# An earlier first normalisation, three batches loaded at the start, and another order of the first stack loads

### Which function is being tuned?

```python
h  = layernorm(x)                                        # per batch
h  = h + global_latent_attn(rmsnorm(h, norm1_w), ...)    # 16 heads, causal, keys from a latent of 64
h  = h + local_gqa_attn(rmsnorm(h, norm2_w), ...)        # 16 heads, causal, window of 64
x1 = x + layernorm(h)
f  = layernorm(x1)                                       # 2 of 8 experts per token
y  = sum over the two: comb * (silu(f @ w1[e]) * (f @ w3[e])) @ w2[e]
return x1 + layernorm(y)
```

### Which lines change?

VectorE computes the first batch's statistics before it waits for the constants, and normalises the batch before it scales the weights; TensorE's wait for the scaled weights moves from the setup to the first projection. The rows of batches 0, 1 and 2 are loaded at the start, each with a semaphore of its ring slot, and the later loads move up by one place. For item 0 the sync engine issues the stack loads of groups 0 and 1 as soon as the writes of the keys and of the first query part are issued, and only then the writes of the second query part, followed by the loads of groups 2 and 3.

```diff
-XLOADS = {-1: 2, 0: 3, 1: 4, 3: 5, 5: 6, 7: 7}
+XLOADS = {-1: 3, 0: 4, 1: 5, 5: 6, 7: 7}
...
-        x_in = sem("x_in")
+        x_in = [sem(f"x_in{n}") for n in range(HRING)]
...
             load_x(1)
+            load_x(2)
+
+            def restack_part(k, i):
+                r, n = k % 2, PARTS[i]
+                sp.wait_ge(hi_done, 3 * k + i + 1)
+                sp.wait_ge(*freed(("parts", k, n)))
+                for part in two:
...
-                        restack(k + 1)
-                        if k < 0:
-                            for g in range(KVH):
-                                load_stacks(0, g)
+                        if k >= 0:
+                            restack(k + 1)
+                        else:
+                            for i in range(len(PARTS)):
+                                restack_part(0, i)
+                                for g in range(2 * i - 2, 2 * i):
+                                    if g >= 0:
+                                        load_stacks(0, g)
...
-            pe.wait_ge(setup_v, 2)
...
             def project(k, t):
                 l, key = ITEMS[k][0], ("project", k, t)
+                if k == 0 and t == 0:
+                    pe.wait_ge(setup_v, 2)
...
+            norm_stats(0)
             dve.wait_ge(A["const_in"], 16)
...
             v.tensor_copy(downT[:, 1, :], PR[1][0:LAT, 0:P]).then_inc(setup_v, 1)
+            layer_norm_h(0)
             dve.wait_ge(nw_in, 32)
             dve.wait_ge(wts_in, 16 * 5)
...
-                    dve.wait_ge(x_in, 16 * (b + 1))
+                    dve.wait_ge(x_in[b % HRING], 16 * (b // HRING + 1))
...
-                        if s == at["norm"][0]:
+                        if s == at["norm"][0] and k + 2 > 0:
                             norm_stats(k + 2)
-                        if l == 0 and s == at["norm"][2]:
+                        if l == 0 and s == at["norm"][2] and k + 2 > 0:
                             layer_norm_h(b)
```

More of the change, by code:

```diff
@@ L440, in load_x @@
                 sp.dma_start(Hs[:, b % HRING, :, :], dram["x"][b * S:(b + 1) * S, :].rearrange("(t p) n -> p t n", p=P)
-                             ).then_inc(x_in, 16)
+                             ).then_inc(x_in[b % HRING], 16)
             load_x(0)
@@ L463, in _ @@
             load_x(1)
+            load_x(2)
[4 more added lines that the diff above has]
+                for part in two:
+                    if n < 2:
+                        sp.dma_start(q_stack[r][n, part].rearrange("d h s -> h d s"), hl_q[:, n, part, :].bitcast(F32)
+                                     ).then_inc(unstacked[n], 16)
+                    else:
+                        sp.dma_start(k_stack[r][:, part].rearrange("g d k s -> g d (k s)"),
+                                     hl_k[:, :, :].rearrange("p k s -> p (k s)").bitcast(F32)
+                                     ).then_inc(unstacked[n], 16)
             def restack(k):
@@ L471, in restack @@
                         sp.wait_ge(q_stacked[g], 16 * (k - 1))
[L472 to L482, removed]
+                for i in range(len(PARTS)):
+                    restack_part(k, i)
             def load_stacks(k, g):
@@ L935, in _ @@
             v.memset(eps_rms[:, :], EPS_RMS).then_inc(A["eps_set"], 1)
[L937 to L954, removed]
             ns = Steps(dve, norm_v, 1 << 20, 0)
@@ L991, in layer_norm_h @@
                 v.tensor_tensor(vv[:, :], vv[:, :], rr0[:, :], ALU.mult).then_inc(var_ready[0], 1)
+            norm_stats(0)
+            dve.wait_ge(A["const_in"], 16)
+            for o, i in ((before_b, "before"), (ones_b, "ones")):
+                v.tensor_copy(o[:, :], K(i))
+            v.memset(zeros_b[:, :], 0.0)
+            v.tensor_copy(base[:, :], K("region"))
+            v.tensor_copy(token2[:, :], K("place"))
+            dve.wait_ge(setup_pe, DH)
+            v.tensor_copy(downT[:, 0, :], PR[0][0:LAT, 0:P])
+            v.tensor_copy(downT[:, 1, :], PR[1][0:LAT, 0:P]).then_inc(setup_v, 1)
+            layer_norm_h(0)
+            dve.wait_ge(nw_in, 32)
+            dve.wait_ge(wts_in, 16 * 5)
+            dve.wait_ge(setup_pe, 2 * DH)
+            for a in range(DH):
+                v.tensor_scalar(W[0][:, a, 0:D], W[0][:, a, 0:D], normw[:, 0, a:a + 1], None, ALU.mult)
+                v.tensor_scalar(W[0][:, a, D:NPROJ], PR[2][:, P * a:P * (a + 1)], normw[:, 0, a:a + 1], None, ALU.mult)
+            for a in range(DH):
+                last = v.tensor_scalar(W[1][:, a, :], W[1][:, a, :], normw[:, 1, a:a + 1], None, ALU.mult)
+            last.then_inc(setup_v, 1)
             def rope(k, t):
```

### What did one profiled run look like?

How to read it: one execution, slowest core, us unless ns; L and a number is a source line. 1 busy time by engine, 2 the same in 40 slices (tenths; PEclk the granted TensorE clock), 3 DMA queues, 4 the chain that set the end, 5 groups by cost and what they waited for, 6 DMA issues and landing times. The chain is left out here.

```text
span 1345.4 us, 30069 instructions
## 1 busy us (share of the span) xinstructions
PE 1147.8 (85%) x9450; PEld 967.0 (72%) x9451; DVE 862.4 (64%) x2462; ACT 603.2 (45%) x1195; POOL 244.5 (18%) x219
## 2 busy tenths in 40 slices
PE   3679999888998997773199999999999999999960
PEld 1445556565656565553199999999999999999960
DVE  5446557768677767555465765857676767657537
ACT  4357776767576766441222423324232424233216
POOL 4110011113131311224201111111111111111110
PEclk9679999999899999876599999999999999999985
DMA  3668768868786868836832324141423333241216
GB/s 88 159 141 171 172 149 184 204 152 210 164 205 164 203 167 196 226 106 221 293 120 53 99 38 120 25 124 34 103 55 79 78 79 71 40 126 32 34 17 250
DMA packets 106230, 173.35 MB, mean 129 GB/s; under 512 B 9968, under 2 KB 74224, under 8 KB 102000
## 3 DMA queue, kind: packets, MB, share of 16 engines
q1 hardware_dynamic: 91504, 149.73, 43.2%
q0 software_dynamic: 13440, 17.97, 7.8%
q10 hardware_dynamic: 1152, 4.19, 0.8%
HBM read 112.69 MB, written 59.16 MB: 128 GB/s over the span
## 5 line engine op out<-in xcount | busy, mean ns | idle before, releaser
L1356 PE MATMUL HB<-hx,hi 128*128 128x256 f32 x1152 | 325.9, 283 | 2.3 <-DVE lx L1475 2.3
L1356 PE MATMUL HB<-lx,hi 128*128 128x256 f32 x1152 | 322.3, 280 | 0.0
L1356 PE MATMUL HB<-hx,lo 128*128 128x256 f32 x1152 | 322.2, 280 | 0.0
L828 ACT ACTIVATE probs<-SC 128x1024 f32<-128x1024 f32 (+2 forms) x288 | 251.9, 904 | 149.0 <-PE SC L616 93.4
L1444 ACT ACTIVATE gate_s<-HB 128x256 f32<-128x256 f32 x288 | 107.9, 382 | 346.5 <-PE HB L1356 346.5
L1356 PEld LDWEIGHTS HB<-hx,hi 128*128 128x128 f32 x1152 | 218.9, 190 | 2.7 <-DVE lo L1461 2.7
L1506 DVE TENSOR_TENSOR prod<-gate_s,HB 128x256 f32<-128x256 f32 x288 | 120.7, 419 | 155.2 <-ACT gate_s L1444 112.3
L1356 PEld LDWEIGHTS HB<-lx,hi 128*128 128x128 f32 x1152 | 217.3, 189 | 0.0
L1356 PEld LDWEIGHTS HB<-hx,lo 128*128 128x128 f32 x1152 | 217.1, 188 | 0.0
L1318 POOL DMA_INDIRECT ys<-ysb,dest_u x72 | 113.6, 1578 | 532.9 <-ACT ysb L1428 506.2
L1366 PE MATMUL YB<-hi,hh 128*128 128x256 f32 x576 | 162.3, 282 | 3.6 <-DVE lh L1510 3.0
(11 more groups left out here) (157 smaller groups left out, 1635.5 us busy)
## 6 DMA issues: line engine op xcount, KB each, us to landing
QS<-q_stack SPq DMA_DIRECT2D x64, 512.0 KB, 10.8
KS<-k_stack SPq DMA_DIRECT2D x64, 384.0 KB, 9.1
raw<-in_w SPq DMA_DIRECT2D x96, 256.0 KB, 3.3
q_stack<-hl_q SPq DMA_DIRECT2D x64, 256.0 KB
xg<-xs SPq DMA_DIRECT2D x38, 260.0 KB, 2.9
k_stack<-hl_k SPq DMA_DIRECT2D x32, 256.0 KB
ys<-pads SPq DMA_DIRECT2D x1, 4352.0 KB, 15.6
Hs<-in_x SPq DMA_DIRECT2D x8, 512.0 KB, 14.1
```

Source lines behind the costliest of these rows:

```text
L828: return nc.scalar.activation(spread(probs[:, 0, at:at + 1], dst), spread(SC[c % 2][:, 512 * bank:512 * bank + 1], src), ACT.Exp, scale=SCALE)
L1356: last = mm(out, w[:, a, c], x[:, s, a, :], start=(a == 0 and p == 0), stop=(a == DH - 1 and p == 2))
```

### How fast was the old version?

| | |
|---|---|
| median of 3 runs | 1349.45 us (1348.48 to 1351.08) |
| the profiled execution | 1347.16 us, its span 1345.4 us |
| PE, DVE, ACT, POOL busy | 1147.8, 862.4, 603.2, 244.5 us |
| granted TensorE clock, mean over the span | 0.932 |
| 60 to 75 us: PE, DVE, ACT busy | 5.63, 2.46, 3.87 us of 15 |
| 120 to 150 us: PE, DVE, ACT busy | 28.45, 18.91, 22.21 us of 30 |

### Did it help?

The edit saved 1.2% of the run time.

The changed kernel took 1334.81 us in the median of 4 runs (1326.23 to 1337.33), the kernel before, run beside it, 1350.26 us: a ratio of 0.9883, 95% interval 0.9849 to 0.9917, or 15.8 us off 1350.26. The profiled execution took 1336.67 us, with a span of 1334.9 us against 1345.4 us before.

A forecast was written before the change was run, and what follows sets the result against it. The first 100 us were taken as bound by waits, not a busy engine. Terms 9.5 + 2 + 1.5 = 13 us, less about 2 us for full DMA queues, leave 11 us: 1338.5 us, range 1334.5 to 1343.5.

The forecast's parts named there:

- the removed wait: First 100 us: VectorE's 17.48 us wait for the third batch's rows goes entirely, about 9.5 us of the chain.
- The first stacks: First scores at 57.21 us: first query stack's load issued and landed about 2 us sooner, behind two query writes, not four.
- The 2 us that the forecast took off: 55 to 65 us: second item's stack writes meet groups 2 and 3 and fourth batch's rows on full DMA engines.
- The early normalisation: Setup: only the 1.39 us of statistics and their aggregation saved; first projection at 22.66 us starts about 1.5 us sooner.
- The forecast let nothing change behind the first items: Later kernel: nothing changes but the order of loads with slack, so 11 us stay.
- The strongest way to no gain: Groups 2 and 3 and next item's stacks each stall TensorE like the removed wait, some 14 us together: 1351 us.

### Why was the prediction right in its cause and off in its sizes?

The forecast was 1338.5 us, 11 us less than before, and at most 15 by its range; by the ratio it is 15.8 us. The step that failed is the largest term of the sum: the removed wait was priced at 9.5 us, and 12 to 13 us went with it. The main cause of the outcome is the one that was named: VectorE's wait of 17.5 us for the third batch's rows, which also held ScalarE and, through it, TensorE:

```profile
75.87 1.22 PE L623 MATMUL SC<-QS,KS 128*128 128x512 f32 x2 [10.23 <-ACT probs L828]
```

With the earlier row loads alone the kernel took 0.9897 of the time before, 13.9 us of 1346.98, and the whole change 0.9891 on the same chip; with the new order of the stack loads alone it took 1.0006.

**The wait was priced at 9.5 us, and it was worth 12 to 13.** The starts of ScalarE's 288 exponentials in the attention serve as marks. From the first to the eleventh the kernel before takes 27.17 us, the changed one 14.19 us, the one with the early rows alone 14.35 us: 12.8 to 13 us less. (In three more traces with early rows, of the changed kernel again, without its early normalisation, and with GpSimd's fills moved, it is 14.5 to 15.3 us.) This was the term that was mis-sized. The forecast took 9.5 us of the 10.47 us in which ScalarE stood. Between the first and the fifth exponential, around the stand-still, 10.9 us went away (16.37 to 5.49 us). Another 2.1 us went away after it, between the fifth and the eleventh (10.80 to 8.70 us; 8.7 us in every trace with the early rows). There the kernel before restarted slowly. The windows from 68 to 81 us, of the kernel before and of the changed one (busy time and count of PE, PEld, DVE, ACT, POOL; granted clock; DMA share; GB/s):

```profile
68.00:81.00 13.00, 5.13 (x30) 3.44 (x30) 6.48 (x20) 5.17 (x9) 0.00 (x0) 0.50 0.29 59
```

```profile
68.00:81.00 13.00, 13.00 (x82) 7.30 (x78) 5.83 (x13) 8.96 (x15) 2.44 (x3) 1.00 0.64 197
```

Before, TensorE stood from 65.63 to 75.87 us, and its granted clock was 0.50 (1.2 of 2.4 GHz) in the whole window, over the stand-still's last part and the restart; the changed kernel keeps 1.00 there. The Trainium skill, "TensorE: Matmul & The Clock Gate", Part 1, says that the throttled clock is the default and that activity releases it; these two rows agree. That the slow clock makes up all of the 2.1 us was not tested by itself.

**The first stacks were to bring 2 us, and bring 0.7 us at most in the end.** The forecast expected the first query stack to be loaded sooner, because two query writes instead of four stand ahead of it. The first scores do start 2.3 us sooner, but half of the reason given fails: the load is issued at 49.35 us as before (49.32), and lands in 5.46 us instead of 7.76. The lead is then lost at the second item. From the 11th to the 21st exponential the changed kernel takes 17.60 us, the early rows alone 15.99 us and the kernel before 16.00 us. The row that shows it is TensorE's idle time of 2.02 us at 87.21 us, where it waits for the second item's first query stack, landed at 87.12 us (the early rows alone: 86.46 us). So the 21st exponential starts at 87.96 us with the new order and at 88.06 us without it. Counted from the keys' first write (36.92 us with the early rows alone, 37.08 to 37.89 us in the three traces with both), it comes 0.4 to 0.7 us sooner with the new order. The 2 us that the forecast took off for just this meeting of loads were a fair size (1.6 us are lost); they nearly cancel the stacks' term.

**The early normalisation was to bring 1.5 us, and brings none.** The forecast had the first projection start sooner by the statistics that leave the chain. It took VectorE's work at the length it has alone, and this failed. The statistics did leave the chain, but the normalisation that follows now lies next to the fills of the key masks on GpSimd. A multiplication of 0.16 us lasts 1.34 us, to 16.18 us, when a fill that began at 14.27 us ends (16.16 us); one of the four normalisations, 0.40 us long by itself, lasts 2.09 us, to 18.90 us, beside the next fill (16.86 to 18.75 us). The Trainium skill, "SBUF — State Buffer", section "SBUF: two separate sides", says that VectorE in some of its forms and GpSimd share a port pair that one holds for a whole instruction while the other stands; the two lengths of each of these operations agree. With the four fills moved out of the setup the multiplication takes 0.16 us and the four normalisations 1.37 us together instead of 3.44, the projection starts 3.26 us sooner, and the keys' first write is issued at 33.28 us instead of 37.51. So moving the fills is worth 4.2 us there, and the 21st exponential comes sooner by as much. Not all of it belongs to the early normalisation: in the kernel before, too, the four normalisations ran beside a fill and took 2.95 us:

```profile
16.75 2.95 DVE L988 TENSOR_SCALAR Hs<-Hs,mv,rr 128x256 f32<-128x256 f32 x4
```

What moving the fills would bring without the early normalisation was not run.

**What is left.** At the 21st exponential the change stands at 13.65 us in the profiled pair, and the forecast's sum at 13 before and 11 after its deduction. Behind that point the profiled pair loses and the median wins. In the profiled execution 0.3 us are given back to the end of the attention, 1.5 us from there to the first gate activation, and 1.3 us after it: 10.5 us. The forecast let nothing change behind the first items, but the later attention is not fixed: when the same kernel was profiled again, it was over 5 us shorter from the 21st exponential to the last (501.76 against 507.40 us). Three places make up the difference and a little more (one step goes 0.9 us the other way), and in each TensorE's granted clock was 0.50 for a while in the first trace where it was 1.00 in the second: 3.63 against 2.00 us from the 22nd exponential to the 23rd, right behind the stall of 2.02 us, 3.70 against 2.09 us from the 98th to the 99th, and 28.06 against 24.87 us from the 275th to the last, where the same eight matmuls took 3.40 us at 0.50 and 2.00 us at 1.00. So the new stall can cost more than itself: in both traces TensorE stood there, 2.02 and 2.10 us, and in one of them the clock was 0.50 from 88.7 to 92.0 us. The same holds before the second step, where TensorE stood 1.78 and 1.85 us. Why the clock falls in one execution and not in the other, and whether the new stack order makes it rarer, stays open.

What the median's 15.8 us have above the 13.65 us of the 21st exponential comes from no term of the forecast. The medians of the changed kernel and of the early rows alone, 1330.90 and 1333.66 us with overlapping intervals, do not tell these two kernels apart. The strongest way to no gain, stalls for groups 2 and 3 and for the next item's stacks as long as the old wait, did not come: behind its first scores and up to 125 us TensorE stands nowhere longer than 0.8 us, but for the 2.02 us above. Its price of 14 us was loose, too: two such waits of 9.5 us would be 19.

### What carries over to other kernels?

Price a wait to the point where the next stage runs at its usual pace again, not to its last idle microsecond: here the restart added 2.1 us to 10.9. Before an operation is moved earlier, look at what the neighbouring engines do at its new place; here moving VectorE's work brought none, and moving GpSimd's fills away from it then brought 4.2 us to the same spot. A load that a later stage needs belongs ahead of the bulk of the queue: 512 KB of rows, put in behind eight stack loads, held three engines, and with the load in the setup no engine waited for them.

### What did the runs show of the hardware that was not expected?

VectorE's statistics are not held by GpSimd's fills of the key masks: in the kernel before, the four operations at 14.27 us take 1.39 us beside a fill that runs from 14.26 to 16.15 us, as long as the 1.41 us that they take at 5.00 us in the changed kernel, before any fill. One normalisation of 0.40 us takes 2.09 us beside the next fill.

The windows view gives a granted clock of 1.00 for 15 to 27 us, though the first projection's matmuls start 0.64 us apart there and 0.32 us apart after it. This holds for the kernel before and the changed one. The clock's records begin at 26.9 and 27.2 us in these two traces and at 22.0 us with GpSimd's fills moved, and in all seven traces the first record falls between the last matmul at the wide spacing and the first at the narrow one. Ahead of it the column tells nothing, and the spacing of the matmuls has to be read.
